# Weighing the values in column tiles of 32, with sums by a matrix of ones, in a kernel of two attentions and a mixture of experts

### What does this kernel compute?

```python
# stage 1: attention over pixels, with projections to 32 channels
q, k, v = wq @ xf, wk @ xf, wv @ xf              # each (4, 32, 1024)
att = softmax(einsum('bmi,bmj->bij', k, q), axis=2)
agg = einsum('bij,bmj->bmi', att, v)
t = tokens(xf + wo @ agg)                        # (4, 1024, 64)
# stage 2: attention of the normed tokens with themselves
z = layernorm(t)
t = t + softmax(z @ z.T) @ z
# stage 3: the best two of 8 experts
z = layernorm(t)
p = softmax(z @ router_w + router_b)
top_p, top_i = top_k(p, 2); top_p /= top_p.sum()
t = t + sum_k top_p[k] * (z @ expert_w[top_i[k]] + expert_b[top_i[k]])
```

### What was edited?

- The values of a key tile are weighed in four products of 256 columns, each into 32 partitions of `acc1` (columns 0 to 255). The values' tile has 32 columns, without the one of ones.
- For images 0 to 2 the sums are made by four more products with a matrix of ones, into columns 256 to 511.
- For image 3 the sums come from the `mx` scores: ScalarE exponentiates each of them with its row's maximum subtracted and adds up (`sum_row`), and the ring buffer comes free behind that, no longer behind the maximum. The row maxima are kept negated for it.
- `project_out` multiplies by a block matrix of four blocks, and fetches the sums with a matrix `pick`.
- `xst` has two homes, one for even and one for odd images. ScalarE's rounding of x of images 2 and 3 is issued while image 0 is weighed.
- v of image 1 is projected in the head, before the scores of image 0 are exponentiated.
- VectorE's splits of the weights and its mask of the expert bias are moved among the row maxima of image 1 and behind them; some memsets go.

```diff
-HEAD = [("w3", 0), ("q", 0), ("k", 0), ("vx", 0)] + per_tile("mx", 0) + [("q", 1), ("k", 1), ("mr", 0)]
+HEAD = [("w3", 0), ("q", 0), ("k", 0), ("vx", 0)] + per_tile("mx", 0) + [("q", 1), ("k", 1), ("vx", 1), ("mr", 0)]
...
-        xst = sb("xst", [P, N], F32R)
+        xst = two("xst", [P, N], F32R)
...
-        val = two("val", [P, T, C])
+        val = two("val", [P, T, M])
...
+            if name[:-1] == "mx" and b in BY_ROWS:
+                return s_row, T * BY_ROWS.index(b) + int(name[-1]) + 1
...
+            def quarter(b, j, q):
+                return prob1[:, j % DEEP, :].rearrange("p (h q n) -> p q h n", h=2, q=4)[:, q]
             def weigh1(b, j):
                 if j == 0 and b:
                     pe.wait_ge(s_agg, b)
                 if j == 0 and b == 3:
                     pe.wait_ge(s_gbs, 1)
-                weigh(acc1, val[b % 2], prob1, j, s_p1, s_av1, b)
+                pe.wait_ge(s_p1, T * b + j + 1)
+                for q in range(4):
+                    mm = pe.matmul(acc1[q * M:(q + 1) * M, 0:QUARTER], val[b % 2][:, j, :], quarter(b, j, q),
+                                   start=(j == 0), stop=(b in BY_ROWS and j == T - 1))
+                if b in BY_ROWS and j == T - 1:
+                    mm.then_inc(s_av1, 1)
+            def sum1(b, j):
+                for q in range(4):
+                    mm = pe.matmul(acc1[q * M:(q + 1) * M, QUARTER:2 * QUARTER], ones[:, :], quarter(b, j, q),
+                                   start=False, stop=(j == T - 1))
+                if j == T - 1:
+                    mm.then_inc(s_av1, 1)
...
                 weigh1(b, j)
                 weigh1(b, j + 1)
+                if b not in BY_ROWS:
+                    sum1(b, j)
+                    sum1(b, j + 1)
...
-                for t in range(4):
-                    o = (t % 2) * 2 * (C + 1)
-                    mm = pe.matmul(buf[:, t // 2, o:o + 2 * (C + 1)], agg[:, t * P:(t + 1) * P],
-                                   wo_blk[:, :, :].rearrange("p h c -> p (h c)"), start=True, stop=True)
+                for h in range(2):
+                    mm = pe.matmul(buf[:, h, 0:4 * C], agg[:, h * P:(h + 1) * P],
+                                   wo_blk[:, :, :].rearrange("p q c -> p (q c)"), start=True, stop=True)
+                    if b not in BY_ROWS:
+                        mm = pe.matmul(buf[:, h, 4 * C:4 * C + 4], agg[:, QUARTER + h * P:QUARTER + (h + 1) * P],
+                                       pick[:, :], start=True, stop=True)
...
             project_qk("q", 1)
             project_qk("k", 1)
-            keep_clock(3)
+            project_v(1)
             max_row(0)
-            keep_clock(3)
+            keep_clock(4)
...
             weigh_pair1(0, 6)
-            project_v(1)
             max_row(1)
...
+            def sum_row(b, tile):
+                buf = flat(filled(act, f"mx{tile}", b))
+                act.wait_ge(s_mx, T * b + tile + 1)
+                act.activation(buf, buf, ACT.Exp, bias=rowmax[:, tile:tile + 1],
+                               accum_out=rsum1[b % 2][:, tile:tile + 1]).then_inc(s_row, 1)
...
-            for j in range(4):
+            for j in range(3):
                 exp1(0, j)
+            round_x(2)
+            exp1(0, 3)
...
-            for j in range(4, T):
-                exp1(0, j)
+            exp1(0, 4)
+            exp1(0, 5)
+            round_x(3)
+            exp1(0, 6)
+            exp1(0, 7)
             copy_agg(0)
-            values(1)
             max_row(1)
-            round_x(2)
...
             max_row(2)
+            sum_row(3, 0)
             copy_att2(0)
             exp1(2, 0)
+            sum_row(3, 1)
...
-            for tile in range(T):
+            for tile in range(5):
                 row_max(1, tile)
-            negate_max(1)
             dve.wait_ge(s_er, 3)
             dve.tensor_tensor(e2[:, :], e_in[:, :, :].rearrange("p e c -> p (e c)"), e1[:, :].bitcast(F32),
                               ALU.subtract).then_inc(s_es, 1)
+            row_max(1, 5)
```

More of the change, by code:

```diff
@@ L36 @@
 DEEP = 4
+QUARTER = N // 4
+BY_ROWS = (3,)
 def per_tile(name, b):
     return [(f"{name}{t}", b) for t in range(T)]
-HEAD = [("w3", 0), ("q", 0), ("k", 0), ("vx", 0)] + per_tile("mx", 0) + [("q", 1), ("k", 1), ("mr", 0)]
+HEAD = [("w3", 0), ("q", 0), ("k", 0), ("vx", 0)] + per_tile("mx", 0) + [("q", 1), ("k", 1), ("vx", 1), ("mr", 0)]
 FIRST = [("st0", 0), ("st1", 0), ("mx0", 1), ("st2", 0), ("mx1", 1), ("st3", 0), ("mx2", 1), ("mx3", 1), ("st4", 0),
-         ("mx4", 1), ("st5", 0), ("mx5", 1), ("st6", 0), ("mx6", 1), ("st7", 0), ("mx7", 1), ("vx", 1), ("mr", 1),
-         ("po", 0)]
+         ("mx4", 1), ("st5", 0), ("mx5", 1), ("st6", 0), ("mx6", 1), ("st7", 0), ("mx7", 1), ("mr", 1), ("po", 0)]
 SECOND = [("st0", 1), ("st1", 1), ("st2", 1), ("q", 2), ("st3", 1), ("k", 2), ("st4", 1), ("vx", 2), ("st5", 1),
@@ L105, in build @@
         wo4 = sb("wo4", [C, 4, M])
+        ones = sb("ones", [P, M])
         w1 = sb("w1", [P, 2, 3, M], F32R)
@@ L109, in build @@
         vx2 = sb("vx2", [P, M + C], F32R)
-        wo_blk = sb("wo_blk", [P, 2, C + 1])
+        wo_blk = sb("wo_blk", [P, 4, C])
+        pick = sb("pick", [P, 4])
         e_in = sb("e_in", [P, E, C])
@@ L146, in build @@
         rinv1 = sb("rinv1", [P, T])
+        rsum1 = two("rsum1", [P, T])
         tdiv = sb("tdiv", [P, T, C])
@@ L208, in build @@
         s_mx = sem("rowmax_ready")
+        s_row = sem("rows_summed")
         s_nm = sem("negmax_split")
@@ L304, in _ @@
                 sp.dma_start(w3[n * M:(n + 1) * M, :, :], w.unsqueeze(1).to_broadcast([M, 2, C])).then_inc(s_w3, 16)
-            sp.wait_ge(s_const, 1)
-            for h in range(2):
-                sp.dma_start(wo4[:, 2 * h, :], wo).then_inc(s_wol, 16)
+            sp.dma_start(wo4[:, :, :], wo.unsqueeze(1).to_broadcast([C, 4, M])).then_inc(s_wol, 16)
             load_x(1)
@@ L335, in _ @@
         def _(pool):
-            pool.memset(wo4[:, :, :], 0.0).then_inc(s_const, 1)
+            pool.memset(ones[:, :], 1.0).then_inc(s_const, 1)
             pool.memset(ident[:, :], 0.0).then_inc(s_pool, 1)
@@ L340, in _ @@
                                pattern=[[-1, P]], channel_multiplier=1).then_inc(s_const, 1)
[L341 to L344, removed]
+            pool.memset(nmax[:, :, :].bitcast(F32), 0.0).then_inc(s_pool, 1)
+            pool.wait_ge(s_pool, 2)
+            pool.memset(qst[0][ROW:ROW + 2, :].bitcast(F32), 1.0).then_inc(s_pool, 1)
             pool.wait_ge(s_pool, 3)
-            pool.memset(qst[0][ROW:ROW + 2, :].bitcast(F32), 1.0).then_inc(s_pool, 1)
-            pool.wait_ge(s_pool, 4)
             pool.memset(qst[1][ROW:ROW + 2, :].bitcast(F32), 1.0).then_inc(s_const, 1)
             pool.wait_ge(s_const, 3)
+            pool.memset(pick[:, :], 0.0)
             pool.memset(wo_blk[:, :, :], 0.0).then_inc(s_const, 1)
@@ L357, in _ @@
             pool.memset(tile_mask[:, :], 1.0).then_inc(s_pool, 1)
-            pool.wait_ge(s_pool, 5)
+            pool.wait_ge(s_pool, 4)
             pool.affine_select(out=tile_mask[:, :], in_=tile_mask[:, :], compare_op=ALU.is_ge, fill=0.0, base=0,
                                pattern=[[-E, T]], channel_multiplier=1).then_inc(s_pool, 1)
-            pool.wait_ge(s_pool, 6)
+            pool.wait_ge(s_pool, 5)
             pool.affine_select(out=tile_mask[:, :], in_=tile_mask[:, :], compare_op=ALU.is_ge, fill=0.0, base=E - 1,
@@ L372, in split_x @@
                 pool.wait_ge(s_xr, b + 2)
-                first = xst[C:P, :]
+                first = xst[b % 2][C:P, :]
                 pool.tensor_tensor(first, xin[C:P, b, :], first.bitcast(F32), ALU.subtract).then_inc(s_xs, 1)
@@ L388, in residual @@
                 pool.tensor_tensor(yres[:, :, :], ysum[:, :, :], tok2[b % 2][:, :, :], ALU.add).then_inc(s_pool, 1)
-                pool.wait_ge(s_pool, 7 + b)
+                pool.wait_ge(s_pool, 6 + b)
                 pool.wait_ge(s_gbs, b + 1)
@@ L402, in _ @@
             split_x(2)
+            split_x(3)
             rstd(0, s_ve1, s_rs1, sm1)
-            split_x(3)
             rstd(1, s_ve1, s_rs1, sm1)
@@ L441, in project_qk @@
                         pe.wait_ge(s_xs, h + 1)
-                    rows = xst[:, h * CHUNK:(h + 1) * CHUNK]
+                    rows = xst[b % 2][:, h * CHUNK:(h + 1) * CHUNK]
                     pe.matmul(buf[0:ROW, h, :], w1[:, which].rearrange("p r m -> p (r m)"), rows, start=True, stop=False)
@@ L451, in project_v @@
                 for tile in range(T):
-                    toks = xst[:, col(tile):col(tile) + P]
+                    toks = xst[b % 2][:, col(tile):col(tile) + P]
                     o = (tile % 4) * (M + C)
@@ L499, in weigh1 @@
                     pe.wait_ge(s_gbs, 1)
-                weigh(acc1, val[b % 2], prob1, j, s_p1, s_av1, b)
+                pe.wait_ge(s_p1, T * b + j + 1)
[10 more added lines that the diff above has]
+                    mm.then_inc(s_av1, 1)
```

(78 more changed lines are left out.)

### What does the profiler show before the change?

The page is one execution under the profiler, slowest core; times in us unless marked ns, Lnnn a source line. Parts: engine busy times, 40 slices in busy tenths (PEclk is TensorE's granted clock), DMA queues, the critical chain, the costliest instruction groups (busy, mean ns, idle before and its releaser), DMA issues.

```text
span 222.6 us, 2932 instructions
## 1 busy us (share of the span) xinstructions
PE 206.3 (93%) x1075; PEld 105.1 (47%) x1075; DVE 143.4 (64%) x358; ACT 107.6 (48%) x166; POOL 62.5 (28%) x75
## 2 busy tenths in 40 slices
PE   7899899969989989999999999899999999998993
PEld 2454443543643434643543445334445343477773
DVE  2589865776334898168189665836775282798970
ACT  2630664283675476564654544765645567201110
POOL 8230000044040030003001268730177751017260
PEclk9999999996999999999999999999999999999999
DMA  4661000000000000000000000020000002000021
GB/s 105 145 148 43 3 0 0 0 1 0 3 1 0 0 0 3 0 0 0 3 0 1 0 3 1 0 47 0 3 0 0 0 3 49 0 0 3 0 47 47
DMA packets 3341, 3.67 MB, mean 16 GB/s; under 512 B 2176, under 2 KB 2432, under 8 KB 3328
## 3 DMA queue, kind: packets, MB, share of 16 engines
q1 hardware_dynamic: 3328, 3.50, 6.9%
HBM read 2.45 MB, written 1.05 MB: 16 GB/s over the span
## 4 chain that ended last, share of the span: by engine, by line
PE 67%; DVE 18%; ACT 5%; POOL 4%; issue 2%; DMA 1%; SPq 1%; DVEq 0%; POOLq 0%
PE acc L490 22%; DVE rowmax L1107 7%; PE ring L551 6%; PE ring L596 6%; PE ring L552 5%; PE ring L465 4%; PE ring L483 4%; PE acc L626 3%; POOL sm L368 3%; PE ring L443 2%; PE ring L454 2%; PE ring L455 2%; PE ring L444 2%; DVE stats L1140 1%; DVE tok L1186 1%
## 5 line engine op out<-in xcount | busy, mean ns | idle before, releaser
L902 ACT ACTIVATE prob<-ring,shift 128x1024 f32<-128x1024 f32 x32 | 35.6, 1112 | 27.6 <-PE ring L552 27.5
L1107 DVE TENSOR_REDUCE rowmax<-ring 128x1 f32<-128x1024 f32 x32 | 37.9, 1219 | 15.6 <-PE ring L465 15.4
L899 ACT ACTIVATE prob<-ring 128x1024 f32<-128x1024 f32 x32 | 32.1, 1024 | 20.1 <-PE ring L483 19.9
L368 POOL TENSOR_TENSOR sm<-sm,minus_half 128x8 f32<-128x8 f32 x8 | 15.8, 1975 | 85.4 <-DVE sm L1150 85.4
L490 PE MATMUL acc<-prob,val 128*64 128x512 f32 x128 | 32.0, 622 | 0.0
L490 PE MATMUL acc<-prob,u 128*64 128x512 f32 x128 | 31.0, 606 | 0.0
L1246 DVE TENSOR_TENSOR prod<-ring,gate 128x1024 f32<-128x1024 f32 x16 | 19.4, 1221 | 9.3 <-PE ring L596 8.8
L551 PE MATMUL ring<-zst 128*128 128x512 f16 x64 | 24.5, 383 | 0.4 <-DVE rowmax L1107 0.4
L552 PE MATMUL ring<-zsw,zst 128*128 128x512 f16 x64 | 24.3, 379 | 0.0
L483 PE MATMUL ring<-kst,qst 98*128 98x512 f32 x64 | 21.4, 425 | 2.2 <-ACT prob L899 0.9
L465 PE MATMUL ring<-qst,kst 96*128 96x512 f32 x64 | 22.4, 436 | 0.6 <-DVE rowmax L1107 0.4
(11 more groups left out here) (155 smaller groups left out, 311.0 us busy)
## 6 DMA issues: line engine op xcount, KB each, us to landing
xin<-in_x SPq DMA_DIRECT2D x8, 256.0 KB, 3.9
out<-ob SPq DMA_DIRECT2D x6, 128.0 KB, 2.3
e_in<-in_L_ffn_expert_w SPq DMA_DIRECT2D x2, 128.0 KB
out<-ob SPq DMA_DIRECT2D x4, 64.0 KB, 2.0
eb_in<-in_L_ffn_expert_b SPq DMA_DIRECT2D x8, 2.0 KB
wo<-in_L_conv_wo SPq DMA_DIRECT2D x2, 8.0 KB, 2.4
r_in<-in_L_ffn_router_w SPq DMA_DIRECT2D x2, 2.0 KB
w<-in_L_conv_wq SPq DMA_DIRECT2D x1, 16.0 KB, 3.5
```

The costliest lines, as they stand in the source:

```text
L368: pool.tensor_tensor(sm[:, 3, :], sm[:, 2, :], minus_half[:, :], ALU.pow).then_inc(s_rs, 1)
L899: act.activation(prob1[:, j % DEEP, :], flat(filled(act, f"st{j}", b)), ACT.Exp).then_inc(s_p1, 1)
L902: act.activation(prob2[:, j % DEEP, :], flat(filled(act, f"s{j}", b)), ACT.Exp, bias=shift[:, :], accum_out=rsum2[b % 2][:, j:j + 1]).then ...
L1107: dve.tensor_reduce(rowmax[:, tile:tile + 1], flat(filled(dve, f"mx{tile}", b)), AX.X, ALU.max).then_inc(s_mx, 1)
```

### How long did it take before?

| what | value |
|---|---|
| time, median of 3 runs | 223.43 us (223.21 to 224.67) |
| the profiled execution: its own time, its span | 224.33 us, 222.6 us |
| busy: PE, DVE, ACT, POOL | 206.3, 143.4, 107.6, 62.5 us |
| share of the chain that ended last: PE, DVE, ACT, POOL | 67%, 18%, 5%, 4% |
| PE's weighing of the first attention (L490, values), 128 passes | 32.0 us |
| ACT's exponential of 128x1024 with a sum (L902), mean | 1.11 us |
| ACT's exponential of 128x1024 without (L899), mean | 1.02 us |
| POOL's split of x (L374), 3 of them | 7.5 us, mean 2.51 us |
| filler products on PE (L632), 29 of them | 10.4 us |

### What was predicted before the run?

The prediction took TensorE to bound the kernel nearly everywhere. Its terms, -5.5 (hole) + 3 (column tiles) - 2 (image 3) + 1.4 (stalls) = -3.1 us, gave 220.3 us, range 215.5 to 225.5.

### Did it help?

Change in run time: -0.43%.

| what | before | after |
|---|---|---|
| time, median of 20 runs each | 224.05 us | 223.12 us |
| ratio of the two | | 0.9957, 95% interval 0.9938 to 0.9976 |
| the profiled execution: its own time, its span | 224.33, 222.6 us | 222.76, 221.0 us |
| busy: PE, DVE, ACT, POOL | 206.3, 143.4, 107.6, 62.5 us | 203.0, 145.1, 115.7, 61.1 us |

The gain is clear of noise and under half of the forecast. The time lies inside the forecast range, and the likeliest class (faster by over 1%) did not come.

What follows compares the result with a forecast made beforehand.

Steps and rivals of the forecast that it cites:

- the likeliest class: Whole kernel: faster by over 1%, chance 0.55, against 0.21 for within 1% and 0.24 for slower.
- The hole of x and image 1's values: TensorE's wait for the split of image 2's x: of 1.9 + 3.5 + 1.6 us, 5.5 counted as gained.
- The weighing in column tiles: Images 0 to 2: four tiles overlap as two do; more weight loads cost 0.25 us per pair, 3 us in all.
- The strongest case for slower: Images 0 to 2: four-tile passes held by weight loads, 0.08 us each; 8 us more, about 226 us; slower 0.24.
- The stalls by ScalarE's eight exponentials: Image 3's extra exponentials, 1.11 us each, hold buffers of a ring of three: 1.4 us of stalls charged.
- Image 3's shorter weighing: No sums on TensorE for image 3 saves about 0.8 us per pair, 3.2 us; 2 counted as gained.

### Why was the prediction right in its direction and wrong in its sum?

The main cause: the change gained 4.0 us where x's part of it (two homes for x, an earlier rounding, image 1's values in the head) closed a hole. It then lost 3.4 us, 3.1 of them to image 3's row sums on ScalarE, which held buffers that TensorE was waiting for; image 3's shorter weighing gave back 1.2. With the row sums taken out, and all four images' sums made by ones, the kernel took 220.78 us, a ratio to the kernel before of 0.985, where the whole change gave 0.9957 (223.12 us). With x's part alone, in the old weighing, it took 219.80 us, a ratio of 0.9796. Measured between marks that all kernels share, the stretch from image 0's second attention to its expert bias took 46.07 us before, 49.48 with the change, 46.38 without the row sums.

Term by term:

- **The hole of x and image 1's values, forecast as 5.5 us gained.** Right in kind, somewhat too large: x's part timed alone gained 4.72 us, and the same stretch of the whole change 3.99. The clock came back as well: in the kernel before TensorE idled 2.29 us for GpSimd's split, and the weighing behind it was granted 0.66 of 2.4 GHz (part of it ran at 1.2 GHz); without that wait it had 1.00. Which piece of x's part gives how much was not tried. The lead then lasted to the end of the kernel with x's part alone, so the later layer norms do not take it back.
- **The weighing in column tiles, forecast as 0.25 us more for each pair, 3 us in all.** The mechanism did not come. Four tiles of 32 columns overlapped as fully as two of 64 had: a pair's values took 1.00 us and its sums 0.86, against 1.87 for both before. More weight loads cost nothing that shows. What did cost was not in the sum, 1.05 us for images 0 to 2: the sums now need a product of their own in the output projection, 1.30 us an image where it was 1.00, and VectorE's splits of the weights, moved among image 1's row maxima, ended these 0.88 us later. The strongest case for slower, passes held at 0.08 us each by their weights (a figure that no row of the trace gave), did not come: a pass took 0.06 us (1.00 us over 16).
- **The stalls by ScalarE's eight exponentials, forecast as 1.4 us.** This is the step whose failure left the gain so far under the forecast: the mechanism was named, and its size was 3.1 us (49.48 with the row sums against 46.38 without), over twice the forecast. The forecast took the price from ScalarE's load, 9.22 of 17 us busy. ScalarE's idle time did not help. In the kernel before, TensorE took the buffer of image 3's tile 5 at 119.74 us when its maximum had ended at 119.68; with an exponential of 1.09 us and a read of its sum behind the maximum, TensorE waited 1.33 us. A second wait, of 1.31 us, came at tile 1, whose maximum was done at 93.05 us while its row sum began at 94.80, behind a copy and an exponential of 1.02 us in ScalarE's list (read from the trace; another place for it was not tried). At tile 4 the row sum stood behind a small exponential that waited for VectorE, and the copy of the weighed values came late by it: with tile 4's row sum one place earlier in the list, and tile 5's one place later, 1.1 us came back, and the ratio was 0.9878; the waits at tiles 1 and 5 stayed at 1.3 us. With the eight exponentials cut to an eighth of their columns, 0.34 us each, these two fell to 0.6 us.
- **Image 3's shorter weighing, forecast as 2 of 3.2 us gained.** Right in kind, and too large: from the expert bias of image 0 on to image 2's second attention TensorE was busy 3.67 us less than without row sums (38.06 against 41.73), and 1.58 us of it reached the time. The rest became waits for image 0's summed experts (1.4 us, by 0.5 without row sums) and for image 1's layer norm (1.0 us). Against the kernel before the gain was 1.22 us.

The sum as the trace has it is -3.99 + 3.41 - 1.22 = -1.80 us between the marks, where -3.1 was forecast; the spans of the two profiled executions differ by 1.6 us, and the medians by 0.93. The profiled execution of the kernel before was 0.3 us above its median and that of the changed kernel 0.4 us below, so the median is what counts and the marks tell where it came from. Term by term, with x's part and the row sums as timed alone, it is -4.72 for the hole, +1.05 for the tiles, +3.10 for the stalls and -1.22 for image 3. That the forecast was not further off is luck: the tiles, 2.0 us too dear, made up for the stalls, 1.7 us too cheap. What was left between the marks is the hole and image 3's saving, each taken some 0.8 us too large.

The Trainium skill ("TensorE: Matmul & The Clock Gate", "Measured speedup vs the span model") gives 2.38 times for three column tiles of 32 at once, a fifth less than three. This case's traces show no such loss in the step from two tiles to four: passes start in groups, two passes of 512 columns every 0.429 us before and four of 256 every 0.216 us after, 1.99 times of two. No run here shows one tile alone.

### What carries over to other kernels?

When a step is put between a buffer's last reader and its release, look up when the buffer is next wanted: where the old release came just in time, the new step's whole length is a wait, and spare time on the engine that does it does not help. Price such a step per buffer, from the end of the reader and the start of the product that takes the buffer over, and not from the engine's load. And where a change has a part that closes a visible hole and a part that trades work between engines, time them apart: here the first alone was worth 2.0%, the whole change 0.4%.

### What was not expected of the hardware?

Four column tiles of 32 with 256 columns each ran with no visible cost of their weights, although a weight load stands before every pass. Groups of four passes started 0.216 us apart, for the values, with new weights for every key tile, as for the sums, whose weights are always the same ones (0.86 us for 16 passes). The 1.00 us of a pair's values is four such steps and 0.14 us at the change from the product before them; the old form's 1.87 us is four steps of 0.429 us and 0.15.

A small subtraction of VectorE was held up beside GpSimd. In the changed kernel VectorE's two subtractions of 64x8 for the router's weights met GpSimd's split of x; the first of them ended at 41.83 us, the split at 41.81 (start, duration, engine, work):

```profile
39.71 2.31 DVE L1348 TENSOR_TENSOR r_blk<-r_in,r_blk 64x8 fp32r<-64x8 f32 x2
```

```profile
39.44 2.37 POOL L379 TENSOR_TENSOR xst<-xin,xst 64x1024 fp32r<-64x1024 f32 x1 [5.80 <-ACT xst L902]
```

In the kernel with x's part alone they ran when GpSimd was idle, in a sixth of the time:

```profile
45.13 0.35 DVE L1298 TENSOR_TENSOR r_blk<-r_in,r_blk 64x8 fp32r<-64x8 f32 x2
```

Row maxima, which read PSUM, were not held in that kernel: three of them took 3.49 us from 32.20 on while GpSimd's other split ran from 31.77 to 34.15 us, against a mean of 1.22 us for one. The Trainium skill ("SBUF — State Buffer", "SBUF: two separate sides") says that an instruction of VectorE with two SBUF inputs and one of GpSimd that reads SBUF hold a shared pair of ports against each other for a whole instruction; the 2.31 us agree. In the changed kernel these subtractions stand on the chain that ended last, among image 1's row maxima. No run here tried what this delay alone is worth.
